# GpSimd's products behind VectorE's router rows, and the ends of three stages rearranged, in a two-layer kernel with routed experts

## The chip, the cores and the metric

The kernel runs on one core of a Trainium2 chip. The metric is device time in microseconds (us) of one execution. The engines are TensorE (PE, with PEld for its weight loads), VectorE (DVE), ScalarE (ACT), GpSimd (POOL) and SyncE (SP, which only starts transfers). Each engine works through its own list of instructions in order; semaphores tie the lists together.

## The reference

16 sequences of 256 tokens, width 128, all float32. Four residual blocks follow each other, each on a layer-normalised input; the two expert blocks use the same weights.

```python
x = L0_attn_a_x                                    # (16, 256, 128)
x = x + attn_a(layernorm(x))   # layer norm again inside; k softmax over tokens; context = k^T v (4 heads of 32); out = q context, w_out
x = x + ffn(layernorm(x))      # logits = x Wr + br (8 experts); gate, idx = max, argmax of softmax
                               # y = gate * (relu(x W1[idx] + b1[idx]) W2[idx] + b2[idx])
x = x + attn_b(layernorm(x))   # q, k with rotary cos/sin; index score = sum over 4 heads of relu(iq ik^T) * iw
                               # attention over the 32 keys with the highest index score; w_o
x = x + ffn(layernorm(x))
```

## The kernel before

The 4096 tokens lie as 32 tiles of 128 tokens (T = 32); a sequence is two tiles (C = 2), and B = 16 sequences are the items of both attentions.

**Attention A** is a software pipeline over the items, written once per engine. In step s an engine does for item s - lag whatever has lag on its list (`st.on(lag, B)`). The tail of an item is: DVE adds the residual into `X` (lag 2), takes statistics (lag 3) and normalises into the router rows `xf` (lag 4, two buffers, stored to memory by SP); PE turns `xf` (lag 5, `turn_xf`), ACT copies to `xfT` (`xf_out`), PE multiplies with the router's weights (lag 6, `router`), ACT copies to `logits` (`logits_out`). Turn and router product of all items use `bank[6]`: before either, PE waits until the former item's logits have been copied (`after(pe, t["lg"], b)`). From step 18 on only these tails are left.

**A route** (once after each attention) is a chain on DVE with help of ACT and PE. `route_differences` adds the router's bias and takes off the maximum, ACT takes the exponential (`route_exp`), `route_choices` finds the chosen expert, `route_gates` the gate. They run in two parts, tiles 0 to 23 (k = 0, EARLY = 24) and 24 to 31 (k = 1). Then DVE ranks the tokens, PE sums over the partitions (L588, L589), DVE makes one-hot tables (`oneh_slot` in two halves, L1138), PE multiplies them (L601), and the result is the list of rows that POOL gathers. PE fills its waits there with `keep_clock`: transposes of the identity into a bank that nobody reads (L515), 32 before the one-hot products, 32 behind them, 60 ahead of attention B.

**The experts** take 39 tile-expert pairs: POOL gathers rows, PE turns and multiplies, ACT and DVE evict and add. POOL's list is the gathers of the rows, each a DMA_INDIRECT.

**Attention B** is again a pipeline over items, step s on every engine. DVE does in step s the masked logits of item s - 2 (L1291), then four rounds of MAX8 and MATCH_REPLACE8 for item s - 1 that find the 32 best index scores; between the rounds (`beside(i)`) it does other items' work: after round 0 the router rows `xf` of item s - 3 (`xf_b`, L1265) and the shift `nb` (L1240), after round 2 the residual update of `X` (`attended`, L1253), after round 3 statistics. POOL does in step s the rotary products of item s (L482, L484, then the sum L488), two sums over heads (`add_heads`, L467, awaited by DVE's L1277), inverse deviations (`inverse_std`, L459, L461), the output bias onto `X` (L494) and two gathers of rows for item s + 3 (L448). Nothing orders POOL's products against DVE's `xf`; POOL waits there for ACT's copies only. From step 16 on there is no new item; PE turns probabilities, multiplies with the values (L730), turns and routes.

## Time and profile before

| | us |
|---|---|
| median of 3 runs | 520.8 (519.96 to 520.83) |
| the profiled execution | 520.31 |
| its span, first to last instruction | 518.5 |

| stretch, us | what | PE | DVE | ACT | POOL | mean granted clock |
|---|---|---|---|---|---|---|
| 0 to 78 | attention A | 60.38 | 63.75 | 48.89 | 40.56 | 0.98 |
| 78 to 111 | its tails, first route | 22.72 | 19.30 | 5.07 | 6.53 | 0.74 |
| 111 to 190 | experts | 75.54 | 51.50 | 55.82 | 27.34 | 1.00 |
| 190 to 216 | gather, start of attention B | 20.60 | 4.00 | 11.04 | 13.89 | 0.87 |
| 216 to 386 | attention B | 155.37 | 160.67 | 152.39 | 133.65 | 0.97 |
| 386 to 429 | its end, second route | 27.33 | 29.61 | 10.01 | 7.55 | 0.68 |
| 429 to 511 | experts | 76.12 | 51.41 | 54.54 | 59.22 | 0.99 |

The columns from PE on are busy microseconds. The clock is the share of TensorE's full 2.4 GHz that was granted; its two levels read 1.00 and 0.50. In the rows of the trace a tile's buffer number is left out (`xf` for `xf0`, `xf1`; `big` is the large buffer that holds, among others, the rotary operands), "x2" counts instructions merged into one row, and the bracket gives the idle time ahead and what ended it.

### The profile page before, as it was taken

The page shows a single profiled execution, that of the slowest core. Times are in us where ns is not written, and L with a number is a line of the kernel's source. Part 1 is how long each engine was busy: PE and PEld are TensorE (multiplying, and loading weights), DVE is VectorE, ACT ScalarE, POOL GpSimd, SP SyncE. Part 2 cuts the span into 40 slices and gives each one's busy share as a digit, 9 for nine tenths or more (in the row PEclk, how much of TensorE's full clock was granted, in tenths as well). Part 3 has the DMA queues.
Part 4 walks back from the last instruction along what each step waited for, and adds up shares of the span by engine and source line. Part 5 has one row for each costly group of instructions (what it writes and reads, how often), then busy time and mean ns, then how long its engine had stood idle before and what let it go on. Part 6 is the DMA issues. An engine that isn't in the chain of part 4 may idle for free. (4 is left out here: it accounts for less than half of the span.)

```text
span 518.5 us, 11603 instructions
## 1 busy us (share of the span) xinstructions
PE 438.1 (84%) x3048; PEld 383.4 (74%) x3048; DVE 380.2 (73%) x1501; ACT 337.8 (65%) x934; POOL 288.8 (56%) x329
## 2 busy tenths in 40 slices
PE   2689995779999996899888999998985598999991
PEld 1578984779999985677666777775764497999991
DVE  5789995827666641489999999999898474676661
ACT  1468882137767632899987999997793106777760
POOL 4763442057540014798786888886561017677772
PEclk9989997699999997999998999998895589999996
DMA  8842222124431111001111112111001203222210
GB/s 246 275 163 73 73 82 82 1 64 110 115 99 42 37 36 28 10 12 32 32 31 32 31 41 53 32 32 33 20 22 29 33 12 108 78 78 79 73 52 21
DMA packets 45071, 32.42 MB, mean 63 GB/s; under 512 B 13525, under 2 KB 39509, under 8 KB 45013
## 3 DMA queue, kind: packets, MB, share of 16 engines
q1 hardware_dynamic: 39892, 19.11, 13.2%
q0 software_dynamic: 5120, 12.62, 9.0%
q8 instruction: 26, 0.43, 0.3%
q14 instruction: 33, 0.26, 0.2%
HBM read 19.10 MB, written 12.62 MB: 61 GB/s over the span
## 5 line engine op out<-in xcount | busy, mean ns | idle before, releaser
L428 POOL DMA_INDIRECT big<-rows,gidx x64 | 61.3, 957 | 55.6 <-DVE gidx L1153 28.5
L633 PE MATMUL bank<-X,w 128*128 x624 | 83.1, 276 | 1.9 <-ACT X L837 1.5
L643 PE MATMUL bank<-WE,hT 128*128 x624 | 83.2, 276 | 1.7 <-ACT hT L850 1.1
L633 PEld LDWEIGHTS bank<-X,w 128*128 128x128 f32 x624 | 75.8, 192 | 3.4 <-issue 3.4
L643 PEld LDWEIGHTS bank<-WE,hT 128*128 128x128 f32 x624 | 75.9, 192 | 3.2 <-issue 3.2
L672 PE MATMUL bank<-xbT,WB 128*128 128x256 f32 x224 | 62.0, 411 | 7.3 <-ACT iq L891 6.7
L1182 DVE TENSOR_SCALAR hT<-bank,w 128x128 f32<-128x128 f32 x156 | 47.5, 346 | 24.2 <-PE bank L633 12.0
L842 ACT ACTIVATE w<-WE 128x644 f32 x78 | 57.2, 734 | 2.2 <-DVE big L1194 1.2
L448 POOL DMA_INDIRECT X<-x,pidx x32 | 31.6, 988 | 44.9 <-DMA x<-big 37.4
L672 PEld LDWEIGHTS bank<-xbT,WB 128*128 128x128 f32 x224 | 42.0, 203 | 18.4 <-ACT iq L891 12.3
L850 ACT ACTIVATE hT<-bank,w 128x128 f32<-128x128 f32 x156 | 48.4, 365 | 9.2 <-PE bank L633 9.2
L837 ACT ACTIVATE X<-bank 128x128 f32<-128x128 f32 x64 | 17.7, 277 | 54.7 <-PE bank L624 54.7
L1336 DVE MATCH_REPLACE8 wk<-m,wk 128x256 f32<-128x256 f32 x128 | 51.3, 407 | 0.0
L1333 DVE MAX8 m<-wk 128x8 f32<-128x256 f32 x128 | 47.5, 411 | 0.0
L691 PE MATMUL bank<-ik,iq 64*128 64x256 f32 x256 | 39.9, 414 | 0.8 <-ACT big L933 0.7
L1194 DVE SCALAR_TENSOR_TENSOR big<-yb,gm,big 128x128 f32 x78 | 27.6, 354 | 16.4 <-DVE yb L1188 15.6
L434 POOL DMA_INDIRECT out<-big,gidx x32 | 31.5, 986 | 13.3 <-DVE big L1194 7.5
L933 ACT ACTIVATE big<-bank 128x512 f32<-128x512 f32 x64 | 34.7, 595 | 3.5 <-PE bank L691 2.0
L1188 DVE TENSOR_TENSOR yb<-bank,w 128x128 f32<-128x128 f32 x78 | 22.7, 291 | 15.5 <-PE bank L643 15.1
L467 POOL TENSOR_TENSOR head_sum<-big 128x256 f32<-128x256 f32 x32 | 23.3, 730 | 17.9 <-ACT big L938 17.8
L938 ACT ACTIVATE big<-big,iw 128x256 f32<-128x256 f32 x64 | 29.0, 500 | 1.0
L891 ACT ACTIVATE big<-bank,COL 128x256 f32<-128x256 f32 x64 | 28.0, 474 | 2.7 <-PE bank L675 1.6
(164 smaller groups left out, 1030.1 us busy)
## 6 DMA issues: line engine op xcount, KB each, us to landing
WE<-w_experts SPq DMA_DIRECT2D x2, 2048.0 KB, 11.9
rows<-xf SPq DMA_DIRECT2D x32, 128.0 KB, 2.2
rows<-X SPq DMA_DIRECT2D x32, 128.0 KB, 2.5
X<-x SPq DMA_DIRECT2D x4, 512.0 KB, 6.6
x<-big SPq DMA_DIRECT2D x32, 64.0 KB, 1.5
big<-rows,gidx POOLq DMA_INDIRECT x64, 2.8
WB<-w_idx SPq DMA_DIRECT2D x1, 640.0 KB, 5.3
WE<-b SPq DMA_DIRECT2D x1, 512.0 KB, 13.0
```

What stands on the lines that cost most here:

```text
L428: pool.indirect_dma_start(xg[:, j, :], None, rows_dram[n], bass.IndirectOffsetOnAxis(ap=gidx[:, j:j + 1], axis=0)).then_inc(f["g"][j % G_R ...
L448: pool.indirect_dma_start(X[:, t, :], None, x2_dram, bass.IndirectOffsetOnAxis(ap=pidx[:, t:t + 1], axis=0)).then_inc(b_["x"][r], 16)
L633: mm = pe.matmul(bank[r + 2 * (k // 2)][:, k % 2 * P:(k % 2 + 1) * P], w1[st.slot(1, 4)][:, k * P:(k + 1) * P], moving, start=True, stop=True)
L643: mm = pe.matmul(bank[4 + r][:, 0:D], hT[r][:, k, :], WE[:, bass.ds(expert[(s - 2) % EXPERTS], 1), W2_AT + k * D:W2_AT + (k + 1) * D].rear ...
L672: mm = pe.matmul(to, WB[:, i * D:(i + 1) * D], xbT[r][:, :], start=True, stop=True)
L691: mm = pe.matmul(bank[h % 2][:, h // 2 * S:(h // 2 + 1) * S], iq[r][lo:lo + IDX_DIM, h // 2, c * P:(c + 1) * P], ik[r][lo:lo + IDX_DIM, :] ...
L842: act.activation(w1[st.slot(0, 4)][:, :], WE[:, bass.ds(expert[s % LIST], 1), 0:W1_LEN].rearrange("p a w -> p (a w)"), ACT.Copy).then_inc( ...
L850: act.activation(hT[r][:, k, :], bank[r][:, k * P:(k + 1) * P], ACT.Relu, bias=w1[st.slot(1, 4)][:, B1_AT + k:B1_AT + k + 1]).then_inc(f[" ...
L933: act.activation(rel[r][:, c, i::2, :], bank[i][:, :].rearrange("p (h k) -> p h k", h=2), ACT.Relu).then_inc(b_["rel"], 1)
L1182: dve.tensor_scalar(hT[r][:, k, :], bank[2 + r][:, k % 2 * P:(k % 2 + 1) * P], w1[st.slot(1, 4)][:, B1_AT + k:B1_AT + k + 1], 0.0, ALU.add ...
L1333: dve.max(m8[:, c, :], wk[r][:, c, :]).then_inc(b_["v"], 1)
L1336: dve.match_replace(wk[r][:, c, :], m8[:, c, :], wk[r][:, c, :], NEG).then_inc(b_["v"], 1)
```

## The change

Six edits; the arithmetic is the same.

1. POOL waits in step b of attention B, ahead of the rotary products, until DVE has written the router rows of item b - 3.
2. End of attention A: from step 18 PE turns the router rows first, ahead of the former item's router product; items 13 and 15 use `bank[2]`, which is free by then, and the waits on the former item's copies are one item looser. Three identity transposes stand ahead of each such turn. ACT copies in the same order.
3. The differences of tiles 0 to 23 move up on DVE: in attention A from behind the last router rows into step 17, ahead of the last update of `X`, and ACT's exponential into step 18; in attention B from the end of step 16 into step 17, behind the router rows of item 14, and the exponential ahead of the end of ACT's step 17. The gates of the second route go one step later, behind the last router rows.
4. Identity transposes: 8 new ones ahead of the rank sums of each route, 22 for 32 ahead of the one-hot products, 28 for 32 behind them.
5. Ahead of attention B 44 identities for 60, then a wait for the first gathered rows, then 14 more. DVE's first shift goes ahead of the second item's statistics.
6. End of attention B: 10 identities ahead of the turn of the last probabilities, 2 ahead of its value product, 8 ahead of the last turn of router rows.

```diff
-KEEP_ROUTE, KEEP_GATHER = 32, 60
+KEEP_SLOTS, KEEP_ROUTE, KEEP_RANK, KEEP_GATHER, KEEP_STATS = 22, 28, 8, 44, 14
...
+        def late(b):
+
+            return bank[2] if isinstance(b, int) and b >= B - 3 and b % 2 else bank[6]
...
             for s in range(B + 2):
                 b, r = s, s % 2
                 if b < B:
+                    after(pool, tails[1]["xf"], b - 2)
                     pool.wait_ge(b_["pje"], 8 * b + 7)
...
-            def turn_xf(n, b, r, where):
+            def turn_xf(n, b, r, where, spare=0):
                 t = tails[n]
                 pe.wait_ge(t["xf"], b + 1)
-                after(pe, t["xfT"], b)
-                after(pe, t["lg"], b)
+                after(pe, t["xfT"], b - spare)
+                after(pe, t["lg"], b - spare)
...
+                if st.base >= B + 2:
+                    if st.on(5, B):
+                        keep_clock(3, bank[1][:, 0:P])
+                        turn_xf(0, st.item(5), st.slot(5, 2), late(st.item(5)), 1)
                 if st.on(6, B):
-                    router(0, st.item(6), st.slot(6, 2), bank[6][:, S:S + C * E])
+                    router(0, st.item(6), st.slot(6, 2), late(st.item(6))[:, S:S + C * E],
+                           int(st.base >= B + 4))
...
             def route_tensor(n):
+                keep_clock(KEEP_RANK, bank[1][:, 0:P])
...
-                keep_clock(KEEP_ROUTE, bank[2][:, 0:P])
+                keep_clock(KEEP_SLOTS, bank[2][:, 0:P])
...
             keep_clock(KEEP_GATHER, bank[4][:, 0:P])
+            pe.wait_ge(b_["x"][0], 16 * C)
+            keep_clock(KEEP_STATS, bank[4][:, 0:P])
...
+                if st.base == B + 1:
+                    keep_clock(10, bank[2][:, 0:P])
                 if st.on(2, B):
...
+                if st.base == B + 1:
+                    keep_clock(2, bank[2][:, 0:P])
                 if st.on(2, B):
...
+                if st.base == B + 2:
+                    keep_clock(8, bank[2][:, 0:P])
                 if st.on(3, B):
...
+                if st.base == B + 2:
+                    route_exp(0, 0)
...
+                if st.base == B + 1:
+                    route_exp(1, 0)
...
+                if st.base == B + 1:
+                    dve.wait_ge(ld_wb, 48)
+                    dve.wait_ge(rt["exp0"], 1)
+                    route_differences(0, 0)
                 if st.on(2, B):
...
-            shifts(Step(0), 0)
+                if u == -2:
+                    shifts(Step(0), 0)
...
                     if i == 0 and st.on(3, B):
                         xf_b(st)
+                    if i == 0 and st.base == B + 1:
+                        route_differences(1, 0)
...
-                if st.base == B:
-                    route_differences(1, 0)
                 if st.base == B + 1:
                     route_choices(1, 0)
+                if st.base == B + 2:
                     route_gates(1, 0)
```

PE at the end of attention A and in the first route, before: the last turn of router rows (operand `xf`), the last router product (`WR`), the rank sums (`incl`), the identities (`cst` alone) and the one-hot products.

```order
L523 MATMUL bank<-cst,xf 128x128 x2
L509 MATMUL bank<-WR,xfT 128x8 x2
L588 MATMUL bank<-incl,cst 128x8
L589 MATMUL bank<-incl,cst 128x8
L593 MATMUL bank<-WB,bv_rep 128x128
L594 MATMUL bank<-WB 128x128
L515 MATMUL bank<-cst 128x128 x32
L601 MATMUL bank<-oneh_tile,oneh_slot 128x64 x32
L515 MATMUL bank<-cst 128x128 x32
```

And now, where the last two router products stand together:

```order
L520 MATMUL bank<-cst 128x128 x3
L528 MATMUL bank<-cst,xf 128x128 x2
L514 MATMUL bank<-WR,xfT 128x8 x4
L520 MATMUL bank<-cst 128x128 x8
L599 MATMUL bank<-incl,cst 128x8
L600 MATMUL bank<-incl,cst 128x8
L604 MATMUL bank<-WB,bv_rep 128x128
L605 MATMUL bank<-WB 128x128
L520 MATMUL bank<-cst 128x128 x22
L612 MATMUL bank<-oneh_tile,oneh_slot 128x64 x32
L520 MATMUL bank<-cst 128x128 x28
```

The turn of an item has moved ahead of the former item's router product, and identities stand ahead of the turn and of the rank sums.

DVE at the end of attention A, before: router rows (`xf`), the last update of `X` and its statistics, then the differences (three rows on `r_a` and `r_m`) and the first of the choices (`r_c`).

```order
L982 TENSOR_SCALAR xf<-X,mv_1,rs_1 128x128 x2
L1108 TENSOR_TENSOR X<-bank,xres 128x256
L968 BN_STATS stat<-X 128x6 x2
L975 BN_AGGR mv_1<-stat 128x2 x2
L982 TENSOR_SCALAR xf<-X,mv_0,rs_0 128x128 x2
L982 TENSOR_SCALAR xf<-X,mv_1,rs_1 128x128 x2
L1036 TENSOR_TENSOR r_a<-logits,br_bc 128x192
L1038 TENSOR_REDUCE r_m<-r_a 128x24
L1039 TENSOR_TENSOR r_a<-r_a,r_m 128x192
L1046 SCALAR_TENSOR_TENSOR r_c<-r_b,exp,cst 128x192
```

And now:

```order
L1004 TENSOR_SCALAR xf<-X,mv_1,rs_1 128x128 x2
L1058 TENSOR_TENSOR r_a<-logits,br_bc 128x192
L1060 TENSOR_REDUCE r_m<-r_a 128x24
L1061 TENSOR_TENSOR r_a<-r_a,r_m 128x192
L1134 TENSOR_TENSOR X<-bank,xres 128x256
L990 BN_STATS stat<-X 128x6 x2
L997 BN_AGGR mv_1<-stat 128x2 x2
L1004 TENSOR_SCALAR xf<-X,mv_0,rs_0 128x128 x2
L1004 TENSOR_SCALAR xf<-X,mv_1,rs_1 128x128 x2
L1068 SCALAR_TENSOR_TENSOR r_c<-r_b,exp,cst 128x192
```

The three rows of the differences have moved ahead of the last update of `X`, past two pairs of router rows.

DVE at the end of attention B (steps 16 and 17), before: statistics of the last items, the differences, the masked logits of item 15 (`lg`), router rows of item 14.

```order
L1232 BN_AGGR mv_0<-stat 128x2 x2
L1036 TENSOR_TENSOR r_a<-logits,br_bc 128x192
L1038 TENSOR_REDUCE r_m<-r_a 128x24
L1039 TENSOR_TENSOR r_a<-r_a,r_m 128x192
L1291 ISA lg,lmin<-bank,pen 128x256
L1291 ISA lmin 128x1
L1291 ISA lg,lmin<-bank,pen 128x256
L1291 ISA lmin 128x1
L1265 TENSOR_SCALAR xf<-X,mv_0,rs_0 128x128 x2
```

And now:

```order
L1255 BN_AGGR mv_0<-stat 128x2 x2
L1315 ISA lg,lmin<-bank,pen 128x256
L1315 ISA lmin 128x1
L1315 ISA lg,lmin<-bank,pen 128x256
L1315 ISA lmin 128x1
L1288 TENSOR_SCALAR xf<-X,mv_0,rs_0 128x128 x2
L1058 TENSOR_TENSOR r_a<-logits,br_bc 128x192
L1060 TENSOR_REDUCE r_m<-r_a 128x24
L1061 TENSOR_TENSOR r_a<-r_a,r_m 128x192
```

The differences have moved behind the masked logits and the router rows. POOL's and SP's lists hold the same rows as before; POOL's new wait is not a row.

## Rows read from the trace of the kernel before

**Rows 1.** The page's strip of the granted clock, 40 slices of the span

```profile
PEclk9989997699999997999998999998895589999996
```

**Rows 2.** Order of time on DVE: start, length, engine, line, operation, idle before

```profile
250.44 0.59 DVE L1265 TENSOR_SCALAR xf<-X,mv,rs 128x128 f32<-128x128 f32 x2
...
261.85 0.59 DVE L1265 TENSOR_SCALAR xf<-X,mv,rs 128x128 f32<-128x128 f32 x2
...
273.81 0.33 DVE L1265 TENSOR_SCALAR xf<-X,mv,rs 128x128 f32<-128x128 f32 x1
...
273.81 3.41 DVE L1265 TENSOR_SCALAR xf<-X,mv,rs 128x128 f32<-128x128 f32 x2
...
320.16 0.60 DVE L1265 TENSOR_SCALAR xf<-X,mv,rs 128x128 f32<-128x128 f32 x2
...
331.12 0.59 DVE L1265 TENSOR_SCALAR xf<-X,mv,rs 128x128 f32<-128x128 f32 x2
...
353.83 3.43 DVE L1265 TENSOR_SCALAR xf<-X,mv,rs 128x128 f32<-128x128 f32 x2
...
373.30 0.61 DVE L1253 SCALAR_TENSOR_TENSOR X<-bank,pinv,X 128x128 f32<-128x128 f32 x2 [2.42 <-issue]
```

**Rows 3.** Order of time on POOL, at the first collision and in a plain step

```profile
273.67 0.94 POOL L448 DMA_INDIRECT X<-x,pidx  x1 [0.30 <-issue]
274.64 1.27 POOL L482 TENSOR_TENSOR big<-big,cst 128x512 f32<-128x512 f32 x1
...
321.86 1.29 POOL L482 TENSOR_TENSOR big<-big,cst 128x512 f32<-128x512 f32 x1
```

**Rows 4.** Order of time at the end of attention A, DVE and PE

```profile
81.33 0.42 DVE L1108 TENSOR_TENSOR X<-bank,xres 128x256 f32<-128x256 f32 x1 [1.02 <-PE bank L582]
...
83.87 0.60 DVE L982 TENSOR_SCALAR xf<-X,mv,rs 128x128 f32<-128x128 f32 x2 [0.77 <-DMA rows<-X]
...
87.52 1.02 PE L509 MATMUL bank<-WR,xfT 128*128 128x8 f32 x4 [0.47 <-ACT xfT L757]
...
89.33 0.42 DVE L1046 SCALAR_TENSOR_TENSOR r_c<-r_b,exp,cst 128x192 f32<-128x192 f32 x1 [3.81 <-ACT r_b L815]
...
91.30 0.16 DVE L1036 TENSOR_TENSOR r_a<-logits,br_bc 128x64 f32<-128x64 f32 x1
```

**Rows 5.** Order of time in the first route, PE and DVE

```profile
95.79 5.99 PE L515 MATMUL bank<-cst 128*128 128x128 f32 x32
...
98.80 2.35 DVE L1138 TENSOR_TENSOR oneh_slot<-slot_tab,place 128x2048 bf16<-128x2048 bf16 x2
...
101.61 4.11 PE L601 MATMUL bank<-oneh_tile,oneh_slot 128*128 128x64 bf16 x32
```

**Rows 6.** Order of time at the start of attention B, PE, POOL and DVE

```profile
190.00 6.77 PE L515 MATMUL bank<-cst 128*128 128x128 f32 x60 [0.94 <-DVE big L1194]
...
198.06 0.72 POOL L461 TENSOR_TENSOR rs<-vpe,mhalf 128x2 f32<-128x2 f32 x1
...
199.51 0.13 DVE L1240 SCALAR_TENSOR_TENSOR nb<-mv,rs 128x2 f32<-128x2 f32 x1
...
200.60 0.69 PE L660 MATMUL bank<-cst,xb 128*128 128x128 f32 x2 [3.84 <-ACT xb L867]
...
201.77 5.54 PE L672 MATMUL bank<-xbT,WB 128*128 128x256 f32 x14 [0.47 <-ACT xbT L875]
```

**Rows 7.** Order of time at the end of attention B, DVE and PE

```profile
398.01 0.32 DVE L1036 TENSOR_TENSOR r_a<-logits,br_bc 128x192 f32<-128x192 f32 x1
...
399.03 0.41 DVE L1291 CUSTOM_DVE_ANT_0 lg<-bank,pen 128x256 f32<-128x256 f32 x1
...
402.01 2.07 PE L730 MATMUL bank<-vb,prT 128*128 128x128 f32 x8 [0.69 <-ACT prT L915]
...
407.50 0.51 DVE L1265 TENSOR_SCALAR xf<-X,mv,rs 128x128 f32<-128x128 f32 x2
...
410.54 0.22 DVE L1036 TENSOR_TENSOR r_a<-logits,br_bc 128x64 f32<-128x64 f32 x1 [2.53 <-ACT logits L762]
```

26 lines of the change are left out of this document (11 added, 15 removed).

## The prediction

> **What bounds the kernel now.** The program is one chain of stages: attention A, a route (which token goes to which expert slot), experts, attention B, a second route, experts. I read the strips by slice first, then the order of time on VectorE (DVE), GpSimd (POOL) and TensorE (PE) around the places that the change touches. In the clock strip each slice is 12.96 us [rows 1]: it reads 7 and 6 where attention A ends (slices 7 and 8, 78 to 104 us), 7 where attention B begins (slice 16), 8 at two spots inside it (slice 22; slices 28 and 29) and 5 where it ends (slices 31 and 32). These are the places where PE has pauses and then works at the lower of its two levels (1.2 against 2.4 GHz), and the edits lie there. The experts' stages run at the upper level and are not touched.
>
> Inside attention B the step is the distance from one pair of "router row" normalisations (xf) to the next: 11.41 us early (250.44 to 261.85), 10.96 later (320.16 to 331.12) [rows 2]. Two of the sixteen pairs take 3.41 and 3.43 us where a plain one takes 0.60 [rows 2].
>
> All sums are against the profiled execution, 520.31 us, which is 0.5 below the median of the three runs (520.8).
>
> **Part 1, the hold on POOL's products.** The first xf of the pair at 273.81 ran 0.33 us, so the second stood ready at 274.14; the pair ended at 277.22 [rows 2]. POOL was then in a row issue (273.67, 0.94 us) and began its first product at 274.64; two products of 1.27 and the pair's end fall together [rows 3]. In a plain step the product begins 1.70 after the pair (320.16 and 321.86), here 0.83 after it. So the stuck xf was overtaken by the products. With the wait, POOL cannot begin a product before the pair has signalled. Two bounds: if only the products held the xf, the pair ends at 274.41 and 2.81 is saved; if the row issue held it too, it is freed at 274.61, needs 0.33, and 277.22 - 274.94 = 2.3 is saved. I take 2.3, because the second xf was ready half a microsecond before any product ran.
>
> The Trainium skill (SBUF — State Buffer, Who interferes with whom) says that a DVE instruction in a two-port mode and a GpSimd instruction exclude each other on a shared port pair, and that the one that begins first keeps it to its end. Taken for the products alone, it would let the earlier xf win, and the row shows it losing; taken with the row issue as holder, it gives the 2.3, with the products as only holder the 2.8.
>
> What the wait costs: behind it on POOL stand the three products, the two head sums (which DVE waits for), the next inverse deviations and the next row issues. In a plain step the products begin 1.70 - 0.60 = 1.1 after the pair has ended, so the wait is over before POOL comes to it, and its price is nothing. In a collided step the products would begin some 1.2 after the pair's start, still earlier than in a plain step. The price appears only if DVE's pair slides later against POOL (a rival below).
>
> After the second collision DVE's update of X sat 2.42 us (at 373.30 [rows 2]); it is labelled "issue", but what it needs is PE's product of probabilities and values, and PE works at the lower level in that slice, after a pause that the late pair had caused. If the pair is on time there is no pause. Bounds 0 and 2.42; I take 2.2. Part 1: 2 x 2.3 + 2.2 = 6.8 (4.6 to 8.0).
>
> **Part 2, end of attention A.** Now items 13 to 15 go in turn through one bank: turn, copy, router product, copy, and only then the next. The last router product runs at 87.52 for 1.02 us (lower level) [rows 4]. The exponential of the first 24 columns stands on ACT behind all of them, so DVE idles 3.81 to 89.33, does choices and gates in 91.30 - 89.33 = 1.97, and only then takes the last 8 columns [rows 4].
>
> In the new order the differences go into DVE's wait for PE ahead of X: the same three instructions take 399.03 - 398.01 = 1.02 at the end of attention B [rows 7], the wait is 1.02 [rows 4]; I count 0.2 for what sticks out, which delays the last xf little, since that waits for a transfer until 83.87. Choices and gates follow the last xf: 83.87 + 0.60 + 0.05 + 1.97 = 86.5. The last logits: with two banks the turn of item 15 no longer waits for item 14's copy. The pair of item 14 ends 0.77 ahead of the last one, at 83.10 [rows 4], 0.2 later with the differences. At the lower level PE then has a turn (0.69, as the one at 200.60 [rows 6]), a router product and three identities in front of it, some 2.4 to 85.7, and a turn and two router products, 0.69 + 2 x 1.02, so 88.4; at the upper level all is over before 86.5 and DVE's own chain is last. So the last 8 columns begin at 86.5 to 88.4 where they begin at 91.30 now: 2.9 to 4.8. I take 4.4, nearer the upper end, since nine identities and earlier turns fill the very pauses in which the clock now falls.
>
> In the route PE runs 32 identities for 5.99 us from 95.79 and starts the one-hot products only at 101.61, while their first table was ready at 98.80 + 2.35 / 2 = 99.98 [rows 5]. With 22 identities the table is what is late next: at most 1.6, at least nothing (if the clock has not risen by then, the one-hot products run slower). I take 1.2 here. In the second route I take nothing: the clock strip is already back at 8 there (slice 33). Eight identities before the ranks run while PE waits for DVE anyway (DVE's chain from 91.30 to the ranks is longer); their price is nothing unless the ranks come within a microsecond. 28 instead of 32 identities afterwards shorten PE's cover before the experts' first gather; that is a rival's matter. Part 2: 5.6 (2.9 to 6.4).
>
> **Part 3, start of attention B.** DVE's shift (nb) at 199.51 stood behind the second pair of statistics; its input from POOL was there at 198.06 + 0.72 = 198.78 [rows 6]. It moves up 0.7, and with it ACT's normalisation and PE's first turn at 200.60. PE's pause of 3.84 before that turn is now broken: 44 identities at 6.77 / 60 = 0.113 from 190.00 end at 194.97, the turn would come at 199.9, and 14 identities, 1.6 us, lie between, where the gathered rows arrive. That leaves 3.3 us in two pauses. If the clock stays up, the fourteen projections (5.54 now, lower level for most [rows 6]) lose up to half, 2.7: total 3.4. I take 1.0, because the two pauses still outweigh the identities between them. Part 3: 1.0 (0.7 to 3.4).
>
> **Part 4, end of attention B.** The three difference instructions leave the place ahead of the last masked logits, which start 1.02 earlier [rows 7]; through exponential, turn and value product (402.01, 2.07 us, lower level) that reaches the last X. The ten identities before it fit into PE's wait there, minus 0.1. The two gate instructions go behind the last xf (407.50): two of five in the 1.97 above, some 0.7. The eight identities of step 18 may stick out by 0.2. At the upper level the value product would take half, 1.0 less, and the 3.04 from the last xf to the last 8 columns (410.54) some 0.8 less; I count 0.5 of these 1.8. Part 4: 1.0 - 0.1 + 0.7 - 0.2 + 0.5 = 1.9 (1.1 to 3.3).
>
> The stages follow each other through data, so the parts add: 6.8 + 5.6 + 1.0 + 1.9 = 15.3. 520.31 - 15.3 = **505.0 us**. The lower bounds give 4.6 + 2.9 + 0.7 + 1.1 = 9.3, the upper 8.0 + 6.4 + 3.4 + 3.3 = 21.1.
>
> **Rivals.** (a) The identities keep the clock up everywhere: 6.8 + 6.4 + 3.4 + 3.3 = 19.9, 500.4 us. For it: each stands in a pause that the strip marks. Against: several pauses stay near 1.5 to 2 us. (b) They keep it up nowhere: the lower bounds, 9.3, 511.0 us; it also covers a fall at the start of an expert stage, four identities shorter before it. (c) The long step stays: the steps shorten from 11.41 to 10.96 behind the first collision, and the collision may be what shortened them, by setting ACT and POOL apart. Then the six steps up to the second would cost 6 x 0.45 = 2.7 again, and if the collision is another one (with row issues alone), most of the 4.6 is missing too: 508 to 511.8 us. (d) Slower: the hold itself bounds the step. Its place is POOL's first product of each of 13 steps; from the point where the pair ends more than 1.1 later against POOL than in a plain step, each further microsecond is added to POOL's products, its head sums and DVE's wait for them. To eat 15.3 it needs 1.2 per step, a pair 2.3 later; 13 x 1.3 would give 522. No row shows DVE that late: POOL's inverse deviations come before the pair. (e) The change does nothing that counts: the collisions return elsewhere in the same number and the clock undoes the ends, 520 us.
>
> **How the numbers follow.** Forecast (503 to 508) 0.45; (a) 0.15; (b) 0.20; (c) 0.14; (d) 0.03; (e) 0.03. The range 499.5 to 512.5 leaves out a little of (a), the far ends of (b) and (c), and (d) and (e). A measurement of this kernel can tell about 0.2% (1.0 us) from no change: faster 0.94, same 0.03, slower 0.03.
>
> **What would show it.** Part 1: no xf pair over 1.3 us, POOL's products never before the pair's end, no X update waiting over 2 us near the end of attention B. Part 2: the exponential of the first 24 columns before the last logits; the last 8 columns begin within 3 us of the last xf of attention A; one-hot products starting when the first table is there. Part 3: nb ahead of the second statistics; the granted clock of the first projections tells 1.0 from 3.4. Part 4: the last masked logits directly behind the last statistics. I would be wrong if the steps of attention B come out at 11.4 throughout, if a new pair stall of 3 us stands, or if an expert stage starts at the lower clock.

## The result, and the profile after

| | before | after |
|---|---|---|
| median, us | 520.97 (519.96 to 522.49, 10 runs) | 501.14 (499.95 to 504.14, 9 runs) |
| profiled execution, its span | 520.31, 518.5 | 501.7, 499.8 |
| mean granted clock | 0.929 | 0.951 |

The ratio is 0.9625, 95% interval 0.9602 to 0.9647. The forecast was 505.0 with a range of 499.5 to 512.5.

Cut at the same events, the two profiled executions give this (starts on DVE, us):

| from ... to | before | after | gained | forecast |
|---|---|---|---|---|
| start ... last X update of attention A | 81.33 | 80.06 | 1.27 | none |
| ... slot indices of route 1 (part 2) | 24.43 | 17.78 | 6.65 | 5.6 |
| ... first hidden rows of the experts | 7.97 | 8.52 | -0.55 | 0 |
| ... last expert row | 75.86 | 75.76 | 0.10 | 0 |
| ... first head sum of attention B (part 3) | 23.31 | 20.09 | 3.22 | 1.0 |
| ... first xf pair | 26.16 | 26.16 | 0 | 0 |
| ... fourteenth xf pair (part 1) | 152.66 | 143.98 | 8.68 | 6.8 |
| ... slot indices of route 2 (part 4) | 31.91 | 30.42 | 1.49 | 1.9 |
| ... first hidden rows of the experts | 7.97 | 9.45 | -1.48 | 0 |
| ... end of the span | 86.90 | 87.58 | -0.68 | 0 |

The gains add to 18.7, the difference of the spans. Four gains were expected in kind; two small losses at the start of the expert stages and 1.27 us ahead of the first edit were not. The 1.27 belong to no edit. The same pause of 1.83 us ends at 32.61 in both traces; around it TensorE's clock fell before and did not after (length, busy time, granted clock, DMA share, GB/s; before, then after):

```profile
32.00:36.00 4.00, 3.39 (x16) 0.57 0.22 64
32.00:36.00 4.00, 3.18 (x22) 1.00 0.22 65
```

The clock strip of the kernel after (slices of 12.5 us), to be held against [rows 1]:

```profile
PEclk9999999789999999999999999999986669999996
```

The 7 and 6 of slices 7 and 8 have become a 7 and an 8 one slice later; the 7 of slice 16 and the 8s inside attention B are gone; the low digits at its end stay (8, 6, 6, 6, slices 30 to 33). The 8 of slice 3 was the fall at 32 us.

**Attention B.** On VectorE (start us, busy us, engine, line, operation, tiles, count), the pairs that answer to 261.85, 273.81 and 353.83 of [rows 2]:

```profile
251.14 0.60 DVE L1288 TENSOR_SCALAR xf<-X,mv,rs 128x128 f32<-128x128 f32 x2
...
263.10 0.59 DVE L1288 TENSOR_SCALAR xf<-X,mv,rs 128x128 f32<-128x128 f32 x2
...
340.28 0.59 DVE L1288 TENSOR_SCALAR xf<-X,mv,rs 128x128 f32<-128x128 f32 x2
```

On GpSimd, beside the second of them (compare [rows 3]):

```profile
262.96 0.95 POOL L452 DMA_INDIRECT X<-x,pidx  x1 [0.31 <-issue]
263.93 1.29 POOL L487 TENSOR_TENSOR big<-big,cst 128x512 f32<-128x512 f32 x1
265.16 1.29 POOL L489 TENSOR_TENSOR big<-big,cst 128x512 f32<-128x512 f32 x1
```

All sixteen pairs are plain. The first product still starts 0.83 after the pair, as at 274.64 before, and by the records GpSimd loses nothing; yet the pair, which took 3.41 us in that constellation, takes 0.59. The pair also ran beside the row issue (262.96 to 263.91) without harm. So it did before the change: the plain pair at 250.44 [rows 2] runs beside this row issue of the kernel before, all but its last 0.15 us:

```profile
249.84 1.04 POOL L448 DMA_INDIRECT X<-x,pidx  x1 [0.17 <-issue]
```

The steps, from one pair to the next, are 11.37, 11.40, 11.96, 10.59, 10.99, 10.96 and so on. Before, the fourth was 13.44, the eleventh 13.43 and the twelfth 13.75 (now 10.59, 10.59 and 10.78); the others up to the fourteenth pair are equal within 0.05.

**Ends.** At the end of attention A on VectorE, the rows that answer to [rows 4]:

```profile
79.73 0.36 DVE L1061 TENSOR_TENSOR r_a<-r_a,r_m 128x192 f32<-128x192 f32 x1
80.06 0.42 DVE L1134 TENSOR_TENSOR X<-bank,xres 128x256 f32<-128x256 f32 x1
...
82.77 0.60 DVE L1004 TENSOR_SCALAR xf<-X,mv,rs 128x128 f32<-128x128 f32 x2 [0.94 <-DMA rows<-X]
83.28 0.41 DVE L1068 SCALAR_TENSOR_TENSOR r_c<-r_b,exp,cst 128x192 f32<-128x192 f32 x1
...
85.25 0.18 DVE L1058 TENSOR_TENSOR r_a<-logits,br_bc 128x64 f32<-128x64 f32 x1
```

The 3.81 us wait for the exponential is gone, and the last 8 columns follow without a wait: VectorE's own chain is last there. In the first route on TensorE (compare [rows 5]):

```profile
93.71 4.09 PE L612 MATMUL bank<-oneh_tile,oneh_slot 128*128 128x64 bf16 x32 [0.60 <-DVE oneh_slot L1164]
97.62 5.70 PE L520 MATMUL bank<-cst 128*128 128x128 f32 x28
103.57 0.41 PE L635 MATMUL bank<-cst,big 128*128 128x128 f32 x2 [0.25 <-issue]
```

The one-hot products now wait for their table, as forecast. The 28 identities behind them run at the lower level (0.204 each) and end where the first expert's turn starts. At the start of attention B on TensorE (compare [rows 6]):

```profile
192.09 0.44 PE L673 MATMUL bank<-cst,xb 128*128 128x128 f32 x2 [1.40 <-ACT xb L889]
193.00 3.62 PE L685 MATMUL bank<-xbT,WB 128*128 128x256 f32 x14 [0.47 <-ACT xbT L897]
```

The fourteen projections take 3.62 where they took 5.54: the upper level throughout. And the end of attention B, on VectorE, against [rows 7]:

```profile
378.48 0.25 DVE L1255 BATCH_NORM_AGGREGATE mv<-stat 128x2 f32<-128x6 f32 x2
378.68 0.42 DVE L1315 CUSTOM_DVE_ANT_0 lg<-bank,pen 128x256 f32<-128x256 f32 x1
...
386.58 0.61 DVE L1288 TENSOR_SCALAR xf<-X,mv,rs 128x128 f32<-128x128 f32 x2
...
389.71 0.23 DVE L1058 TENSOR_TENSOR r_a<-logits,br_bc 128x64 f32<-128x64 f32 x1 [1.93 <-ACT logits L781]
```

The masked logits stand directly behind the statistics, and the gates (two rows between the last two lines) lie in the wait for the logits. By stretches on TensorE (length, busy time, granted clock, DMA share, GB/s) the clock there is:

```profile
376.00:380.00 4.00, 1.86 (x15) 0.90 0.01 4
380.00:396.00 16.00, 13.57 (x59) 0.50 0.24 34
396.00:400.00 4.00, 2.68 (x23) 0.93 0.02 6
400.00:407.00 7.00, 7.00 (x47) 0.54 0.07 19
407.00:410.00 3.00, 1.10 (x9) 0.99 0.45 117
410.00:414.00 4.00, 3.99 (x21) 0.58 0.38 112
```

It is at the lower level from 380 to 396, again from 400, for most of the second one-hot products and the identities behind them, and once more for the first products of the experts, which take 2.07 us per eight instead of 1.15.

### The profile page after: what moved, and what is told of

It reads as the page before. It is cut to its first block, busy times and chain, and to the rows that moved or that the text cites. A ratio compares the mean times of both kernels' runs of the same rounds, so it can differ in the third digit from the quotient of the medians.

```text
span 499.8 us, 11647 instructions
## 1 busy us (share of the span) xinstructions
PE 434.0 (87%) x3063; PEld 381.3 (76%) x3063; DVE 374.4 (75%) x1501; ACT 337.9 (68%) x934; POOL 290.6 (58%) x329
## 4 chain that ended last, share of the span: by engine, by line
PE 36%; POOL 19%; DVE 15%; issue 14%; ACT 5%; DMA 2%; POOLq 0%; DVEq 0%; ACTq 0%; SPq 0%
PE bank L644 13%; PE bank L654 12%; POOL X L452 4%; POOL big L487 3%; POOL big L489 3%; PE bank L520 2%; POOL rs L465 2%; DVE m L1359 2%; DVE wk L1362 2%; POOL head_sum L471 2%; DVE wk L1301 2%; PE bank L612 2%; PE bank L635 1%; POOL X L499 1%; DVE wk L1307 1%
## 5 line engine op out<-in xcount | busy, mean ns | idle before, releaser
L644 PE MATMUL bank<-X,w 128*128 x624 | 84.7, 280 | 2.9 <-ACT X L860 2.4
L644 PEld LDWEIGHTS bank<-X,w 128*128 128x128 f32 x624 | 77.3, 195 | 4.5 <-issue 4.5
L685 PE MATMUL bank<-xbT,WB 128*128 128x256 f32 x224 | 58.8, 393 | 8.2 <-ACT iq L913 7.6
L685 PEld LDWEIGHTS bank<-xbT,WB 128*128 128x128 f32 x224 | 39.0, 190 | 18.8 <-ACT iq L913 14.0
L704 PE MATMUL bank<-ik,iq 64*128 64x256 f32 x256 | 38.5, 403 | 0.7 <-ACT big L957 0.7
L520 PE MATMUL bank<-cst 128*128 128x128 f32 x203 | 34.3, 339 | 2.3 <-DMA X<-x,pidx 1.4
L520 PEld LDWEIGHTS bank<-cst 128*128 128x128 f32 x203 | 32.2, 184 | 2.8 <-DMA X<-x,pidx 1.6
```

The costliest lines, as they stand in the source:

```text
L520: pe.transpose(where, ident, ident)
L644: mm = pe.matmul(bank[r + 2 * (k // 2)][:, k % 2 * P:(k % 2 + 1) * P], w1[st.slot(1, 4)][:, k * P:(k + 1) * P], moving, start=True, stop=True)
L685: mm = pe.matmul(to, WB[:, i * D:(i + 1) * D], xbT[r][:, :], start=True, stop=True)
L704: mm = pe.matmul(bank[h % 2][:, h // 2 * S:(h // 2 + 1) * S], iq[r][lo:lo + IDX_DIM, h // 2, c * P:(c + 1) * P], ik[r][lo:lo + IDX_DIM, :] ...
```

## The experiments

Each was timed beside the kernel before on the same chip. Ratios are to that kernel, with 95% intervals; the changed kernel's is 0.9625 (0.9602 to 0.9647). My theory: the hold removes the collision (part 1), the moves shorten two chains, and the identities matter only where they keep the clock up. The rivals were that the collision shortens later steps, that it only moves, and that the clock does it all or nothing.

### The hold alone

On top of the kernel before:

```diff
                 if b < B:
+                    after(pool, tails[1]["xf"], b - 2)
                     pool.wait_ge(b_["pje"], 8 * b + 7)
```

> The kernel before with the hold alone: GpSimd's products wait until VectorE's router rows of three steps earlier in the count are through. By the prediction (2 x 2.3 for the two collided pairs and 2.2 for the X update) 6.8 us less than before, about 514.2 against 521.0. Read from the trace of the changed kernel, where the two collided steps are 2.85 and 2.84 shorter and the stretch with the X update 2.97, 8.7 less, about 512.3. Rival one, the long step of 11.4 stays once the collision is gone: six steps of 0.45 come back, 515 to 517. Rival two, the hold only moves the collision to another step: 519 to 521. No pair of router rows over 1.3 us by the first two, one or two of 3.4 by the last.

Measured: 512.89, ratio 0.9855 (0.9823 to 0.9887). All pairs are plain, and from the first pair to the fourteenth it takes 143.96. The steps are 11.37, 11.40, 11.96, 10.60, 10.97: equal to the changed kernel's. So part 1 is worth 8.7 by the traces, 7.5 (5.9 to 9.2) by the times, and the steps shorten with no collision: rival (c) falls.

### The changed kernel without the hold

```diff
-                    after(pool, tails[1]["xf"], b - 2)
                     pool.wait_ge(b_["pje"], 8 * b + 7)
```

> The changed kernel without the hold, everything else kept. If the hold is worth what the prediction gave it, 501.1 + 6.8 = 507.9; if it is worth what the two traces show, 501.1 + 8.7 = 509.8, with two pairs of some 3.4 us, the one 34 us and the other 112 us after the first pair as in the kernel before. If the other edits had already shifted VectorE and GpSimd apart, so that the collisions would not have come back, 501 to 502 and no pair over 1.3 us.

Measured: 509.16, ratio 0.9769 (0.9739 to 0.9798). VectorE at the two places:

```profile
263.65 3.42 DVE L1287 TENSOR_SCALAR xf<-X,mv,rs 128x128 f32<-128x128 f32 x2
...
343.65 3.42 DVE L1287 TENSOR_SCALAR xf<-X,mv,rs 128x128 f32<-128x128 f32 x2
```

Both collisions are back in the same steps. The second holds TensorE up as well. By stretches (columns as above):

```profile
345.00:347.00 2.00, 0.71 (x7) 1.00 0.11 33
347.00:349.00 2.00, 0.81 (x5) 1.00 0.33 93
349.00:351.00 2.00, 2.00 (x8) 0.58 0.14 42
351.00:353.00 2.00, 2.00 (x5) 0.50 0.03 8
```

and its rows there:

```profile
348.11 0.44 PE L672 MATMUL bank<-cst,xb 128*128 128x128 f32 x2 [2.40 <-ACT xb L888]
...
353.91 4.12 PE L684 MATMUL bank<-xbT,WB 128*128 128x256 f32 x12
```

The late pair holds `nb` back, TensorE waits 2.40 us for `xb`, the clock falls right behind the pause, the projections run at the lower level, and the next X update waits 2.39 us (363.09). That is the third term of part 1, as the prediction argued it; in the run after this one the pause is shorter and the fall does not come.

### The hold one product later

```diff
-                    after(pool, tails[1]["xf"], b - 2)
                     pool.wait_ge(b_["pje"], 8 * b + 7)
                     pool.tensor_tensor(qk[r][:, 0:2, :], ..., ALU.mult)
+                    after(pool, tails[1]["xf"], b - 2)
                     pool.tensor_tensor(qk[r][:, 2:4, :], ..., ALU.mult)
```

> The changed kernel with the hold one instruction later: the first product (with the cosine table) is free, the second (with the sine table) waits for the router rows. If the free product is what overtakes the second router row, the pair is stuck until that product ends and no longer: 275.91 - 274.14 + 0.34 = 2.1 instead of 3.1 for the second row, a pair of 2.4 us in two steps, 1.8 longer than a plain one each: 501.1 + 3.6 = 504.7, up to 507.5 if the X update near the end waits for PE again. If it takes two products in a row to keep VectorE out, all pairs are plain and the time is 501. If the row issue ahead of the product is the holder and the product nothing, all pairs are plain as well, since after the row issue the second row would go first: 501.

Measured: 505.78, ratio 0.9694 (0.9659 to 0.9730). VectorE:

```profile
264.20 2.20 DVE L1288 TENSOR_SCALAR xf<-X,mv,rs 128x128 f32<-128x128 f32 x2
```

GpSimd:

```profile
264.06 0.95 POOL L452 DMA_INDIRECT X<-x,pidx  x1 [0.30 <-issue]
265.04 1.28 POOL L486 TENSOR_TENSOR big<-big,cst 128x512 f32<-128x512 f32 x1
266.49 1.27 POOL L489 TENSOR_TENSOR big<-big,cst 128x512 f32<-128x512 f32 x1 [0.17 <-DVE xf L1288]
```

Two pairs of 2.20 (2.4 was expected), the first ending at 266.40, 0.08 after the free product (265.04 + 1.28). The second row, free to go at about 264.53, lost to a product that was recorded only at 265.04; and it is freed when GpSimd has to wait: here ahead of the second product, in the kernel before only ahead of the sum, which needs both products. So the products are the holders, and one that is next in line behind a row issue is enough. TensorE's pause was 1.18 here, its clock stayed at 1.00 up to 365, and the X update did not wait.

One step further the order is the other way round. GpSimd had been waiting for ACT, and the free product started while a pair was running:

```profile
355.18 0.59 DVE L1288 TENSOR_SCALAR xf<-X,mv,rs 128x128 f32<-128x128 f32 x2
355.69 1.23 DVE L1263 SCALAR_TENSOR_TENSOR nb<-mv,rs 128x2 f32<-128x2 f32 x1
```

```profile
355.53 1.37 POOL L486 TENSOR_TENSOR big<-big,cst 128x512 f32<-128x512 f32 x1 [1.12 <-ACT big L913]
```

The pair under way kept its 0.59, the product took 1.37 for 1.28, and the next VectorE row, `nb`, took 1.23 for its plain 0.15. That step is 11.62, against 10.78 in the changed kernel: `xf` is not the only row that a product holds up.

### All identity counts as before

```diff
-KEEP_SLOTS, KEEP_ROUTE, KEEP_RANK, KEEP_GATHER, KEEP_STATS = 22, 28, 8, 44, 14
+KEEP_SLOTS, KEEP_ROUTE, KEEP_GATHER = 32, 32, 60
...
-                        keep_clock(3, bank[1][:, 0:P])
...
-                keep_clock(KEEP_RANK, bank[1][:, 0:P])
...
-            pe.wait_ge(b_["x"][0], 16 * C)
-            keep_clock(KEEP_STATS, bank[4][:, 0:P])
...
-                if st.base == B + 1:
-                    keep_clock(10, bank[2][:, 0:P])
...
-                if st.base == B + 1:
-                    keep_clock(2, bank[2][:, 0:P])
...
-                if st.base == B + 2:
-                    keep_clock(8, bank[2][:, 0:P])
```

> The changed kernel with every count of identity transposes as before (32 before and after the one-hot products in both routes, 60 before attention B, none of the new groups of 3, 8, 14, 10, 2 and 8); hold, banks and order as changed. By the prediction's forecast the identities carried about 1.5 of part 2, 1.2 of the slots, 0.3 of part 3 and 0.5 of part 4: 501.1 + 3.5 = 504.6; by the trace, in which the clock stays up at the start of attention B and falls at the start of the second experts' stage, 501.1 + 2.5 (start of B) + 2 (end of A) + 1.2 (slots) - 1.5 (second experts) = 505.3. Rival: the moves of work alone fill the pauses and the identities are worth nothing: 501. Other rival: they are worth what rival (b) of the prediction says, 511.

Measured: 504.50, ratio 0.9691 (0.9661 to 0.9720), 3.4 more than the changed kernel. Two of the places are clear in the trace: from the last 8 columns to the indices of route 1 it takes 13.75 (12.59 in the changed kernel, up to 13.19 in other runs with the same counts), and from the first statistics to the first head sum of attention B 14.48 for 13.29. The projections there:

```profile
194.93 4.98 PE L681 MATMUL bank<-xbT,WB 128*128 128x256 f32 x14 [0.47 <-ACT xbT L887]
```

So the identities carry 1.2 to 1.3 of part 3. The rest is not the shift alone: from the first statistics to `nb` it takes 1.88 here, 2.04 in the changed kernel and 2.58 before, while from `nb` to the first head sum it takes 12.60, 11.25 and 13.39. Without the new identities TensorE's pause is still shorter than before (2.78 for 3.84) and its projections are already faster (4.98 for 5.54). At the end of attention A the identities carry 0.46 of 4.78 (5.65 against 5.19 from the last X update to the last 8 columns). With 32 before and 32 behind the one-hot products, the experts' first hidden rows come 7.99 and 7.97 after the indices: the two losses in the table above come with the changed counts. At the end of attention B the identities carry nothing: from the fourteenth pair to the indices it takes 30.57 without them, 30.42 with them.

### One bank at the end of attention A

```diff
                 if st.base >= B + 2:
-                    if st.on(5, B):
-                        keep_clock(3, bank[1][:, 0:P])
-                        turn_xf(0, st.item(5), st.slot(5, 2), late(st.item(5)), 1)
...
-                    router(0, st.item(6), st.slot(6, 2), late(st.item(6))[:, S:S + C * E],
-                           int(st.base >= B + 4))
+                    router(0, st.item(6), st.slot(6, 2), bank[6][:, S:S + C * E])
...
-                if st.on(5, B) and st.base < B + 2:
+                if st.on(5, B):
                     turn_xf(0, st.item(5), st.slot(5, 2), bank[6])
```

(and ACT's copies in the order of before)

> The changed kernel with the router rows of attention A's last items in one bank again, in the order of before and without the three identities; the differences ahead of X and the exponential of the first 24 columns behind the second last logits stay. By the prediction's working the last logits then come about where they come now in the kernel before, some 8 us behind the last X, and the last 8 columns wait for them: of the 4.8 us between the last X and the last 8 columns about 1.5 to 2.5 stay and 2.3 to 3.3 are lost, 503.4 to 504.4. Rival: DVE's chain (differences, exponential, choices, gates) was the whole wait and the banks give nothing: 501.

Measured: 503.86, ratio 0.9670 (0.9634 to 0.9706). On VectorE:

```profile
84.98 0.30 DVE L1071 RECIPROCAL gate<-r_m 128x24 f32<-128x24 f32 x1
87.62 0.23 DVE L1051 TENSOR_TENSOR r_a<-logits,br_bc 128x64 f32<-128x64 f32 x1 [2.33 <-ACT logits L776]
```

The wait of 2.33 for the last logits is the share of the second bank, of the earlier turns and of their three identities (the run above puts the new identities at 0.46); from the last X update to the last 8 columns it takes 7.47, against 9.97 before and 5.19 in the changed kernel. The other 2.5 go to the differences and the exponential moved ahead; that is a difference, and they were not run alone. The times alone (2.3 more, the intervals overlap) would not show it.

### The end of attention B as before

```diff
-                if st.base == B + 1:
-                    keep_clock(10, bank[2][:, 0:P])
...
-                    if i == 0 and st.base == B + 1:
-                        route_differences(1, 0)
...
+                if st.base == B:
+                    route_differences(1, 0)
                 if st.base == B + 1:
                     route_choices(1, 0)
-                if st.base == B + 2:
                     route_gates(1, 0)
```

(also without the groups of 2 and 8, and the exponential where it was)

> The changed kernel with the end of attention B as before: differences ahead of the last masked logits, both gates ahead of the last router rows, exponential late, no identities in the last steps. By the prediction 1.0 - 0.1 + 0.7 - 0.2 + 0.5 = 1.9 more, 503.0; by the intervals of the changed kernel's trace (31.9 before, 30.4 after from the last plain pair to the slot indices) 1.5 more, 502.6. Rival: the order is worth 1.7 and the identities in the last steps keep nothing up and only stand in the way, so that 1.7 is lost and some of the 0.3 comes back: 502.4 with the same clock strip at the end of attention B.

Measured: 503.90, ratio 0.9656 (0.9634 to 0.9679). From the fourteenth pair to the indices 31.87, against 30.42 and 31.91: part 4 is worth 1.45. The times alone do not show it (the intervals overlap). The identities in it did not keep the clock up: from 380 to 396 it is at the lower level in the changed kernel.

### 32 identities ahead of the second one-hot products

```diff
-                keep_clock(KEEP_SLOTS, bank[2][:, 0:P])
+                keep_clock((KEEP_SLOTS, 32)[n], bank[2][:, 0:P])
```

> The changed kernel with 32 instead of 22 identities ahead of the one-hot products in the second route alone. In the changed kernel these products run at the lower clock there and the first hidden rows of the second experts' stage come 9.45 after the slot indices instead of 7.97. If the ten identities that were taken out are what let the clock fall, the 1.5 us come back: 499.6. Rival: the clock fell because of the pauses at the end of attention B, 20 us earlier, and the ten identities only lengthen PE's queue: 501 to 502, with the first hidden rows still 9.4 after the indices.

Measured: 500.88, ratio 0.9607 (0.9580 to 0.9633): not to be told from the changed kernel by the times. In the trace the clock is at 1.00 from 398 to 412, the identities behind the products run at 0.116, and the first hidden rows come 7.53 after the indices. With 22 identities six profiled executions show 8.53 to 8.57 in four and 9.45 and 9.46 in two. By these traces the ten identities are worth 1.0, and 1.9 where the clock falls again at the experts. That is no fixed price: the profiled execution here, 499.41, is one of the faster of six (499.25 to 502.82), and of the two later runs with the same 32 one shows 7.56, the other, in which the clock was low from 403 to 410, shows 9.19.

### Identities in the step behind the last projections

```diff
                     after(pe, b_["prT"], b)
+                    if st.base == B:
+                        pe.wait_ge(b_["pje"], 8 * B)
+                        keep_clock(16, bank[2][:, 0:P])
                     turn_probabilities(b, r, 0)
+                    if st.base == B:
+                        keep_clock(4, bank[2][:, 0:P])
...
+                if st.base == B:
+                    keep_clock(4, bank[2][:, 0:P])
```

> The changed kernel with 24 more identities (16, 4 and 4) in the step behind the last projections of attention B, in the pauses of 2.3, 0.7 and 0.7 us before the turns of the probabilities and the value product. In the changed kernel the clock falls to the lower level right behind these pauses, 7 us ahead of the last pair but one. If the fall comes from them, the last two value products, turns and router products run at the upper level: from the last plain pair to the slot indices 28.8, as in the run without the hold where the clock was up there, instead of 30.4, and the experts' start perhaps 1.5 sooner: 498.0 to 499.5. Rival: the clock falls in the next pause anyway, and the identities delay a turn: 501 to 501.5.

Measured: 502.10, ratio 0.9622 (0.9598 to 0.9646): nothing. The pauses are filled and the clock stays up through them, but it falls at 379, behind the next pause, and from the fourteenth pair to the indices it still takes 30.37: the rival.

### Every pause filled, and other counts in the routes

```diff
-                keep_clock(KEEP_RANK, bank[1][:, 0:P])
+                keep_clock((KEEP_RANK, 22)[n], bank[1][:, 0:P])
-                keep_clock(KEEP_SLOTS, bank[2][:, 0:P])
+                keep_clock((KEEP_SLOTS, 32)[n], bank[2][:, 0:P])
...
-                    keep_clock(10, bank[2][:, 0:P])
+                    keep_clock(22, bank[2][:, 0:P])
...
-                    keep_clock(2, bank[2][:, 0:P])
+                    keep_clock(5, bank[2][:, 0:P])
...
-                    keep_clock(8, bank[2][:, 0:P])
+                    keep_clock(16, bank[2][:, 0:P])
```

(with the 24 of the run before)

> The changed kernel with identities in every pause of PE from the last projections of attention B to the second experts' stage: 16, 4 and 4 in the step behind the last projections, 22 and 5 instead of 10 and 2 in the next, 16 instead of 8 before the last turn, 22 instead of 8 ahead of the second ranks, 32 instead of 22 ahead of the second one-hot products. In the run with the first 24 of them alone the fall of the clock came all the same, after the next pause of 2.2 us. If it is the longest pause left that lets the clock fall, it now stays up from the last plain pair to the slot indices (28.8 or less instead of 30.4) and the experts start within 8.0 of the indices: 497.5 to 499. Rival: at the lower level every identity takes twice as long and stands in front of a turn or a router product, so that what the clock gives back the queue takes: 500 to 503, with 31 or more from the last plain pair to the indices.

Measured: 500.62, ratio 0.9599 (0.9561 to 0.9638), executions from 498.3 to 503.8 with mean clocks from 0.979 to 0.959. The slowest execution was profiled; TensorE's rows there:

```profile
378.90 1.02 PE L514 MATMUL bank<-WR,xfT 128*128 128x8 f32 x4 [2.27 <-DVE X L1283]
```

One pause of 2.27 us was left, the clock fell right behind it, and the 22 identities that came next took 4.5 us. From the fourteenth pair to the indices it takes 30.73 there, near the rival's 31; the two executions with the highest mean clock, 498.33 and 498.53, lie where the expectation put them.

On top of the changed kernel, other counts in the routes alone:

```diff
-                keep_clock(KEEP_SLOTS, bank[2][:, 0:P])
+                keep_clock((26, 32)[n], bank[2][:, 0:P])
...
-                keep_clock(KEEP_ROUTE, bank[2][:, 0:P])
+                keep_clock((20, 28)[n], bank[2][:, 0:P])
```

> The changed kernel with other counts of identities in the routes alone: 26 instead of 22 ahead of the one-hot products and 20 instead of 28 behind them in the first, 32 instead of 22 ahead in the second. In the changed kernel the 28 identities of the first route run at the lower level and the first expert's turn stands right behind them, 5.73 after the indices where it was 5.15 before: if they are what delays it, the first hidden rows come 8.0 instead of 8.5 after the indices, and with the 0.6 to 1.9 of the second route 499.2 to 500.5. Rival: without them the clock falls at the first expert's stage, whose first products take 1 us longer: 501 to 502.

Measured: 500.39, ratio 0.9597 (0.9570 to 0.9624). The second route gives its 1.0 again (7.56 to the first hidden rows). In the first both came true and cancel: the turn no longer waits behind identities (8.22 for 8.52), but the experts' first eight products take 2.05, at the lower level, and with 26 identities ahead of the one-hot products the indices come late (13.64 from the last 8 columns, for 12.59 to 13.19 with 22).

### The last pause filled as well

On top of the kernel with every pause filled:

```diff
                 if st.on(4, B):
+                    if st.base == B + 1:
+                        keep_clock(16, bank[2][:, 0:P])
...
-                    keep_clock(22, bank[2][:, 0:P])
+                    keep_clock(12, bank[2][:, 0:P])
...
-                keep_clock((KEEP_SLOTS, 32)[n], bank[2][:, 0:P])
+                keep_clock((KEEP_SLOTS, 42)[n], bank[2][:, 0:P])
```

> The kernel of the run before with every pause filled, and 16 identities more in the one pause of over 2 us that its trace still had at the end of attention B, ahead of the router product in the step behind the last value product but one (TensorE waited 2.27 us there for VectorE's update of X, and the clock fell right behind it); 12 instead of 22 behind that product, 42 instead of 32 ahead of the second one-hot products, where it waited 1.68 us. If a pause of that length is what lets the clock fall, it stays at 1.00 from the last plain pair to the second experts' stage: at most 28.5 from the last plain pair to the slot indices and 7.6 to the first hidden rows, 497 to 498.5 in most executions, and a mean clock over 0.97. Rival: the clock falls there as well with the pauses filled, and the time stays where it was, 500 to 501, with a mean clock under 0.965.

Measured: 498.60 (498.05 to 499.08), ratio 0.9545 (0.9523 to 0.9566), an interval wholly below the changed kernel's; mean clock 0.979 in every execution. Its clock strip:

```profile
PEclk9999999699999999999999999999999989999997
```

and TensorE by stretches:

```profile
372.00:378.00 6.00, 5.22 (x41) 1.00 0.15 44
...
384.00:390.00 6.00, 5.05 (x43) 1.00 0.27 46
...
396.00:401.00 5.00, 4.41 (x37) 1.00 0.01 2
401.00:405.00 4.00, 4.00 (x23) 0.57 0.13 37
```

From the fourteenth pair to the indices it takes 28.18 (30.42 in the changed kernel). The first hidden rows come 8.53 later, not the 7.6 expected, since the clock falls once behind the one-hot products. This version beats both kernels. Two of six executions of the kernel with every pause filled had reached the same mean clock with the one pause still open; with it filled all five do.

## Why the prediction held, and where its terms were off

The measured 501.14 lies in the stated range, but outside 503 to 508, the band that was given 0.45. Nearest is rival (a), 500.4, given 0.15; that is in part luck, since the clock did not stay up at the end of attention B, as (a) has it, while part 1 came out larger and 1.27 us of the profiled gain belong to no edit.

**Part 1** (6.8 forecast; 8.7 measured by the traces, outside its own 4.6 to 8.0; the times, 7.5 with 5.9 to 9.2, cannot tell). The mechanism was right: products overtake the row, and the late pair makes a pause that lowers the clock. Two sizes were off. The step that chose 2.3 per collision, on the ground that the row issue held the row too, failed: the pair ran beside the row issue in 0.59, so the other end, 2.81, was right, and the steps got shorter by 2.85 and 2.84. The trace of before could have told: its plain pairs run beside a row issue too (250.44 and 249.84). The third term, the X update, was bounded by its visible wait of 2.42; its step got shorter by 2.97 (13.75 to 10.78). That the wait costs nothing was right: GpSimd waited for the pair only in the last two steps, 1.44 and 2.32 us in place of waits for ACT, and those steps took no longer.

The Trainium skill (SBUF — State Buffer, Who interferes with whom) says that the one of the two engines that issues first gets the shared pair for the whole instruction and the other is fully blocked. The 2.20 us pair, freed only behind one whole product, agrees with the second half as to the hold, though it ended 0.08 us after the product where a whole row takes 0.33. On who is first, the recorded starts do not tell it: the row was free to go about half a microsecond before the product's start at 265.04, and lost. Where no row issue stood ahead of the product (355.53), the pair that was under way won.

**Part 2** (5.6 forecast; 6.65 to the indices, 6.10 with the loss behind them). The trace of the hold alone, with the code of before up to there, takes 23.27 over the stretch where the kernel before takes 24.43, so 1.2 of the 6.65 may be the one execution. The 4.4 came out as 4.78, the end in which VectorE's own chain is last; the one-hot term as 1.47 where I took 1.2, and the rank sums came 0.40 sooner on top. To put the identities behind the products at nothing was wrong: at the lower level the 28 of them stand in front of the first expert's turn, 0.55.

**Part 3** (1.0 forecast, 3.2 measured). The step that failed is "the two pauses still outweigh the identities between them": the two pauses were 1.39 and 1.40, the clock stayed up, and the value is near the upper end of 3.4, as in rival (a). From `nb` on, the turn (0.44 for 0.69) and the projections (3.62 for 5.54) give 2.1; the shift, put at 0.7, gives 0.54, and another 0.54 lies ahead of the first statistics, where nothing was changed for it.

**Part 4** (1.9 forecast, 1.5 measured). The moved instructions give 0.98 ahead of the last masked logits, all of which reaches the last X update, and 0.58 from there to the last pair, for 1.0 and 0.7; the 0.5 from the clock is not there: the last X update still waits 2.19 (383.83) behind a value product at the lower level. So the sign "no X update waiting over 2 us near the end of attention B" failed too. (The upper end of this part adds to 3.2, not 3.3.)

**The second route and the experts** were put at nothing and lost 1.5 in the profiled execution (about 1.0 of it with the ten identities, the rest with a fall of the clock at the experts that not every execution has). An expert stage that starts at the lower clock was one of the signs named for being wrong, and rival (b) held it.

So the total, 19.8 by medians against 15.3, is too small by parts 1 and 3, partly given back at the second experts' stage. Of the rivals, (a) was half true (end of attention A and start of B), (c) and (d) fell, and (e) too. The 1.27 us ahead of the first edit belong to no part: up to the eighth X update of attention A the code is the same, and it starts at 52.6 to 52.9 in five of the thirteen traces and at 53.6 to 54.1 in eight, the kernel before among these. In just those eight slice 3 of the clock strip reads 8, and 9 in the other five. A profile of one execution carries such a difference into any sum.

## What to carry to other kernels

When a VectorE normalisation now and then takes several times its plain time, look what GpSimd ran at that moment; a wait that lets the short instruction go first can be free. Look through all of VectorE's rows for one that has two lengths, not only the worst. Identities paid at the end of attention B only when they filled every long pause of the stretch: filling some moved the fall, and at the lower level each identity cost nearly double (0.204 for 0.116) in front of real work. Since the clock fell or stayed up in the same code from execution to execution, one profile does not price a count of identities. Count a late instruction's price in the step length it causes, not in the waits that are labelled with it.

## What the chip showed that I had not expected

A product that is next in line behind a GpSimd row issue keeps a VectorE row out before its own recorded start (265.04 against about 264.53), and a stuck row did not get in between two products in a row (3.42 us), only where GpSimd waited (2.20). Whether the product takes hold before its recorded start, or its place in line decides, the records do not tell.

The clock can fall with no long pause ahead of it: in the last experiment it went to 0.50 just behind 401, after one-hot products that had kept TensorE busy since 397.1 (0.59 us of waiting ahead of them), with the clock still at 1.00 while they ran. The same place is low in the changed kernel's first route (97.62, 28 identities at 0.204). Why these products do not hold the clock was not tried.

The steps of attention B repeat to some hundredths of a microsecond from kernel to kernel (11.37, 11.40, 11.96, 10.59, 10.97), collision or not. What makes the first two 0.4 longer than the later ones is in the trace, though no run tested it. In the changed kernel the VectorE row that uses GpSimd's first head sum takes 0.92 in each of the first three steps, and 0.48 from the fourth on:

```profile
246.10 0.92 DVE L1301 SCALAR_TENSOR_TENSOR wk<-big,iw,head_sum 128x256 f32<-128x256 f32 x1 [0.27 <-POOL head_sum L471]
...
291.04 0.48 DVE L1301 SCALAR_TENSOR_TENSOR wk<-big,iw,head_sum 128x256 f32<-128x256 f32 x1 [0.27 <-POOL head_sum L471]
```

```profile
245.27 1.47 POOL L471 TENSOR_TENSOR head_sum<-big 128x256 f32<-128x256 f32 x2
...
291.25 0.87 POOL L471 TENSOR_TENSOR head_sum<-big 128x256 f32<-128x256 f32 x1 [0.31 <-ACT big L962]
```

In the early steps GpSimd goes straight on to the second head sum and the row lies on it; later the second sum starts behind the row, and it is the sum that gets longer (0.87 for 0.73). So a smaller collision of the same two engines, 0.44 per step, is still there. Why the third step is longer again (11.96) stays open.
